# A graph layer with routed experts: two banks for the scores, the third for the norm's transposes, the gate and the counts

### What does this kernel compute?

```python
x = x + gnn(layernorm(x), adj, Wq, Wk)
x = x + ffn(layernorm(x), Wg, bg, bias, W1, b1, W2, b2)

def gnn(f, adj, Wq, Wk):
    Qn, Kn = cos_normalize(f @ Wq.T), cos_normalize(f @ Wk.T)
    att = softmax(where(adj > 0, Kn @ Qn.T, -9e15), axis=1)      # 4096 x 4096
    prop = att @ f                                               # rows without an edge keep f
    return 0.5 * prop + 0.5 * f

def ffn(x, Wg, bg, bias, W1, b1, W2, b2):                        # W1: 8 x 128 x 256, W2: 8 x 256 x 128
    topk_vals, topk_idx = top_k(x @ Wg + bg + bias, 2)
    combine = (one_hot(topk_idx, 8) * softmax(topk_vals)[..., None]).sum(1)
    h = relu(einsum('td,edh->teh', x, W1) + b1)
    return einsum('ted,te->td', einsum('teh,ehd->ted', h, W2) + b2, combine)
```

### What was edited?

Scores alternate between two banks of `ps_s`. The third, `norm_b`, takes the transposes, the gate and the counts of all chunks but the last. The waits that kept these apart from the tiles in `ps_z` go, and tiles may stand on every step. In the last pass (steps 112 to 127) the third group's tiles take steps 117 to 127 at two a step, 22 of 23, where they took nine steps and 18 tiles; the other five stood in the tail at steps 128 to 132, and now one does. One wait (`c_rd`) is added at the end of the loop, since the tail uses the third bank for tiles.

```diff
@@ -89,8 +89,6 @@
             if n0 >= C * S:
                 k = left[0] - FIRST_TILE[g]
                 take = 1 if n0 < DENSE_0 or k % 2 else 2
-            elif p in (TURN_X, GATE) or (p == COUNT and ends_group(c - 1)):
-                take = 0
             else:
                 take = rate
             at_step[n0] = left[:take]
@@ -256,6 +254,7 @@
         z_tail = [ps_s[:, 1, :], ps_s[:, 2, :]]
         d_bank = [ps_s[:, 0, :], ps_z[:]]
         gate_7 = ps_o[:, 2, 0:SUB * E_N]
+        norm_b = ps_s[:, 2, :]
         xt_ps2 = ps_t[:].bitcast(F16).rearrange("p (k h i) -> p k h i", k=PT, h=2)
 
         xs_d = [nc.dram_tensor(f"xs_rows{g}", (TILES[g] * P, 2 * D), F16, kind="Internal").ap()
@@ -631,7 +630,7 @@
                 for b in range(PAIR):
                     v = PAIR * n + b
                     act.wait_ge(s_ps, v + 1)
-                    A.activation(e_f[:, n % 2, b * CH:(b + 1) * CH], ps_s[:, v % 3, :], ACT.Exp, scale=SC).then_inc(e_ok, 1)
+                    A.activation(e_f[:, n % 2, b * CH:(b + 1) * CH], ps_s[:, v % 2, :], ACT.Exp, scale=SC).then_inc(e_ok, 1)
                 act.wait_ge(e_ok, PAIR * (n + 1))
                 A.activation(e_h[:, u], e_f[:, n % 2], ACT.Copy).then_inc(eh_ok, 1)
 
@@ -669,7 +668,7 @@
             def transposed(c):
 
                 act.wait_ge(t_ps, c + 1)
-                A.activation(x2h[:, bass.ds(c * CH, CH)], ps_z[:], ACT.Copy).then_inc(t_h, 1)
+                A.activation(x2h[:, bass.ds(c * CH, CH)], norm_b if c < LAST else ps_z[:], ACT.Copy).then_inc(t_h, 1)
 
             def gate(c):
 
@@ -747,9 +746,9 @@
                 ch = bass.ds(((n >> (S.bit_length() - 1)) & (C - 1)) * CH, CH)
                 for b in range(PAIR):
                     v = PAIR * n + b
-                    if v >= 3:
-                        pe.wait_ge(e_ok, v - 2)
-                    o = ps_s[:, v % 3, :]
+                    if v >= 2:
+                        pe.wait_ge(e_ok, v - 1)
+                    o = ps_s[:, v % 2, :]
                     j = bass.ds(p * SW + b * P, P)
 
                     for s in range(SUB):
@@ -917,26 +916,27 @@
                 pe.wait_ge(sel_ok, g + 1)
                 w = NT[g] * E_N
                 s2 = sel[:].rearrange("p t e -> p (t e)")
-                M.matmul(ps_z[:, 0:w], before[:], s2[:, 0:w], start=True, stop=False, skip_group_check=True)
+                M.matmul(norm_b[:, 0:w], before[:], s2[:, 0:w], start=True, stop=False, skip_group_check=True)
                 for t in range(1, NT[g]):
-                    M.matmul(ps_z[:, t * E_N:w], every[:], s2[:, 0:w - t * E_N], start=False, stop=False,
+                    M.matmul(norm_b[:, t * E_N:w], every[:], s2[:, 0:w - t * E_N], start=False, stop=False,
                              skip_group_check=True)
                 for t in range(NT[g]):
-                    mm = M.matmul(ps_z[:, w:w + E_N], every[:], s2[:, t * E_N:(t + 1) * E_N], start=False,
+                    mm = M.matmul(norm_b[:, w:w + E_N], every[:], s2[:, t * E_N:(t + 1) * E_N], start=False,
                                   stop=(t == NT[g] - 1), skip_group_check=True)
                 mm.then_inc(c_ps, 1)
 
             def transposes(c):
 
                 pe.wait_ge(l2_x, c + 1)
+                bank = norm_b if c < LAST else ps_z
                 for s in range(SUB):
-                    mm = M.transpose(ps_z[:, s * P:(s + 1) * P], xc[:, 0, s, :], ident[:])
+                    mm = M.transpose(bank[:, s * P:(s + 1) * P], xc[:, 0, s, :], ident[:])
                 mm.then_inc(t_ps, 1)
 
             def gate(c):
 
                 pe.wait_ge(t_l, c + 1)
-                bank = ps_z[:] if c < LAST else gate_7
+                bank = norm_b if c < LAST else gate_7
                 for s in range(SUB):
                     o = bank[:, s * E_N:(s + 1) * E_N]
                     i = bass.ds(c * CH + s * P, P)
@@ -965,23 +965,12 @@
                     pe.wait_ge(ktl_ok, C)
                 if n < C * S - 2:
                     scores(n + 2, u)
-                before_n = sum(len(tiles(i)) for i in range(n))
                 if c > 0 and p == TURN_X:
-                    pe.wait_ge(h_ok, before_n)
                     transposes(c - 1)
                 elif c > 0 and p == GATE:
-                    pe.wait_ge(h_ok, before_n)
                     gate(c - 1)
                 elif c > 0 and p == COUNT and ends_group(c - 1):
-                    pe.wait_ge(h_ok, before_n)
                     count(group_of(c - 1))
-                if tiles(n):
-                    if p == TURN_X + 1:
-                        pe.wait_ge(t_l, c)
-                    elif p == GATE + 1:
-                        pe.wait_ge(g_rd, c)
-                    elif p == COUNT + 1 and ends_group(c - 1):
-                        pe.wait_ge(c_rd, group_of(c - 1) + 1)
                 for m in tiles(n):
                     load_owner(m)
                 for i, m in enumerate(tiles(n)):
@@ -998,6 +987,7 @@
                     turn_rows(m)
 
             pe.wait_ge(e_ok, PAIR * C * S)
+            pe.wait_ge(c_rd, len(GROUPS))
             pe.wait_ge(o_free, C)
             for n in range(C * S, END):
                 if n == C * S:
@@ -1203,12 +1193,12 @@
 
                 dve.wait_ge(t_h, c + 1)
                 ch = bass.ds(c * CH, CH)
-                V.tensor_tensor(x2l[:, ch], ps_z[:], x2h[:, ch], ALU.subtract).then_inc(t_l, 1)
+                V.tensor_tensor(x2l[:, ch], norm_b if c < LAST else ps_z[:], x2h[:, ch], ALU.subtract).then_inc(t_l, 1)
 
             def read_gate(c):
 
                 dve.wait_ge(g_ps, c + 1)
-                bank = ps_z[:, 0:SUB * E_N] if c < LAST else gate_7
+                bank = norm_b[:, 0:SUB * E_N] if c < LAST else gate_7
                 V.scalar_tensor_tensor(lg[:], bank.rearrange("p (s e) -> p s e", e=E_N),
                                        1.0 / W_SCALE, gb[:, 0:1, :].broadcast_to([P, SUB, E_N]),
                                        ALU.mult, ALU.add).then_inc(g_rd, 1)
@@ -1263,7 +1253,7 @@
                     dve.wait_ge(k2_ok, 4)
                 nt, w = NT[g], NT[g] * E_N
                 dve.wait_ge(c_ps, g + 1)
-                V.tensor_tensor(over[:, :, 0:nt], ps_z[:, w:w + E_N].unsqueeze(2).broadcast_to([P, E_N, nt]),
+                V.tensor_tensor(over[:, :, 0:nt], norm_b[:, w:w + E_N].unsqueeze(2).broadcast_to([P, E_N, nt]),
                                 by_128[:, 0:nt].unsqueeze(1).broadcast_to([P, E_N, nt]), ALU.is_gt)
                 dve.drain()
                 V.tensor_reduce(used[:], over[:, :, 0:nt], AX_X, ALU.add)
@@ -1273,7 +1263,7 @@
                 V.tensor_reduce(offs[:], pairs[:], AX_X, ALU.add)
                 dve.drain()
                 V.scalar_tensor_tensor(dst_f[:, 0:nt, :], offs[:].unsqueeze(1).broadcast_to([P, nt, E_N]), float(P),
-                                       ps_z[:, 0:w].rearrange("p (t e) -> p t e", e=E_N),
+                                       norm_b[:, 0:w].rearrange("p (t e) -> p t e", e=E_N),
                                        ALU.mult, ALU.add).then_inc(c_rd, 1)
                 dve.drain()
```

### What did one profiled run look like?

One profiled execution on the slowest core, in us unless ns is written; L12 is line 12 of the kernel. 1 busy time (PEld: TensorE's weight loads), 2 busy tenths in 40 slices (PEclk: granted clock), 3 DMA queues, 4 the chain that ended last, 5 costly groups with the idle time before them and its releaser, 6 DMA issues.

```text
span 629.9 us, 18084 instructions
## 1 busy us (share of the span) xinstructions
PE 562.5 (89%) x6821; PEld 432.8 (69%) x6821; DVE 492.0 (78%) x1137; ACT 428.6 (68%) x744; POOL 203.6 (32%) x185
## 2 busy tenths in 40 slices
PE   1465699999999997999999999999999989889972
PEld 0354477777777775777777777777777767667642
DVE  4989677797588885766977897879778978776776
ACT  1468688777777775777777766777777767646751
POOL 4677200020011075000300784503007754511732
PEclk9779899999999998999999999999999999989998
DMA  9800368786435564444344565454445642222343
GB/s 244 299 1 1 122 196 258 226 261 224 142 136 181 183 219 170 172 155 156 130 176 138 168 241 187 153 164 141 174 132 169 221 142 62 66 75 81 87 122 88
DMA packets 67236, 98.59 MB, mean 157 GB/s; under 512 B 4152, under 2 KB 48976, under 8 KB 67152
## 3 DMA queue, kind: packets, MB, share of 16 engines
q1 hardware_dynamic: 58592, 87.83, 42.4%
q0 software_dynamic: 3584, 7.35, 3.8%
q10 hardware_dynamic: 4976, 2.26, 1.5%
HBM read 80.63 MB, written 16.78 MB: 155 GB/s over the span
## 4 chain that ended last, share of the span: by engine, by line
PE 49%; issue 22%; POOL 10%; DVE 9%; DVEq 4%; ACT 4%; ACTq 2%
POOL xs_rows L545 9%; PE ps_o L819 6%; PE ps_o L824 5%; PE ps_o L822 5%; PE ps_s L756 5%; PE ps_s L761 5%; PE ps_s L760 5%; PE ps_s L759 5%; PE ps_y L872 2%; PE ps_y L866 1%; DVEq L1130 1%; PE ps_z L854 1%; ACTq L594 1%; PE ps_y L873 1%; DVE noedge L1047 1%
## 5 line engine op out<-in xcount | busy, mean ns | idle before, releaser
L634 ACT ACTIVATE e_f<-ps_s 128x512 f32<-128x512 f32 x256 | 152.4, 597 | 98.7 <-PE ps_s L761 96.7
L1122 DVE TENSOR_TENSOR e_l<-e_f,e_h 128x1024 bf16<-128x1024 f32 x128 | 159.6, 1247 | 70.0 <-ACT e_h L636 65.1
L819 PE MATMUL ps_o<-xa,e_h 128*128 128x129 f16 x1024 | 181.8, 222 | 0.3
L824 PE MATMUL ps_o<-xa,e_l 128*128 128x129 f16 x1024 | 181.9, 221 | 0.0
L822 PE MATMUL ps_o<-xl,e_h 128*128 128x128 bf16 x1024 | 181.6, 220 | 0.0
L636 ACT ACTIVATE e_h<-e_f 128x1024 f16<-128x1024 f32 x128 | 135.3, 1057 | 4.0
L819 PEld LDWEIGHTS ps_o<-xa,e_h 128*128 128x128 f16 x1024 | 100.5, 98 | 7.9 <-issue 1.7
L822 PEld LDWEIGHTS ps_o<-xl,e_h 128*128 128x128 f16 x1024 | 100.9, 99 | 6.3
L545 POOL DMA_INDIRECT xs_rows<-w_in,idx x56 | 65.3, 1167 | 115.7 <-issue 115.7
L756 PE MATMUL ps_s<-mask_i,noedge 128*128 128x128 bf16 x1024 | 99.3, 220 | 3.1 <-ACT kqh L610 2.4
L824 PEld LDWEIGHTS ps_o<-xa,e_l 128*128 128x128 bf16 x1024 | 100.4, 98 | 0.0
(11 more groups left out here) (206 smaller groups left out, 1026.4 us busy)
## 6 DMA issues: line engine op xcount, KB each, us to landing
adj_in<-in_adj_dram SPq DMA_DIRECT2D x32, 2048.0 KB, 8.9
xs_rows<-xs SPq DMA_DIRECT2D x18, 256.0 KB, 9.0
xs<-xs_rows SPq DMA_DIRECT2D x18, 256.0 KB
ys_rows<-w_in SPq DMA_DIRECT2D x18, 256.0 KB, 2.6
base<-in_x_dram SPq DMA_DIRECT2D x4, 512.0 KB, 6.7
w_in<-in_L_ffn_W_dram ACTq DMA_DIRECT2D x4, 512.0 KB, 9.0
out_dram<-base SPq DMA_DIRECT2D x8, 256.0 KB, 2.9
xs_rows<-w_in,idx POOLq DMA_INDIRECT x56
```

The lines of the kernel that those rows point to most:

```text
L634: A.activation(e_f[:, n % 2, b * CH:(b + 1) * CH], ps_s[:, v % 3, :], ACT.Exp, scale=SC).then_inc(e_ok, 1)
L819: M.matmul(ps_o[:, s, 0:D + 1], e_h[:, u, w], tile(xa, j), start=(j == 0 and s % 2 == 0), stop=False, skip_group_check=True)
L824: mm = M.matmul(ps_o[:, s, 0:D + 1], e_l[:, u, w], tile(xa, j), start=False, stop=True, skip_group_check=True)
L1122: V.tensor_tensor(e_l[:, u], e_f[:, n % 2], e_h[:, u], ALU.subtract).then_inc(el_ok, 1)
```

### How fast was the old version?

| what | value |
|---|---|
| median of three runs (lowest to highest) | 630.13 us (629.45 to 632.63) |
| time of the profiled execution | 631.62 us |
| its span | 629.9 us |
| TensorE busy | 562.5 us (89%) |
| VectorE busy | 492.0 us (78%) |
| ScalarE busy | 428.6 us (68%) |
| mean of one exponential of 512 columns (L634) | 597 ns |
| TensorE busy from 280 to 320 us | 40.00 of 40.00 us |
| TensorE busy from 480 to 520 us | 38.42 of 40.00 us |
| TensorE busy from 520 to 560 us | 35.76 of 40.00 us |

### Faster or slower?

The edit cost 1.3% of the run time.

The changed kernel takes 639.61 us (638.34 to 640.27) against 630.95 us (four runs): ratio 1.0134, 95% interval 1.0111 to 1.0157, so slower by 7 to 10 us. The profiled spans are 629.9 us before and 637.7 us after.

The account below looks back on a forecast made before the run. The prediction took TensorE to bound the main loop. Gaps saved, tiles added to the loop, tail relief and a later exponential summed as -5 + 4.0 - 1.5 + 0.6, about -2 us, giving 627.9 us (624 to 632).

Parts of the forecast that it names:

- some 5 us of gaps ahead of the hidden matmuls are saved: Main loop: four TensorE gaps before hidden matmuls or behind a skipped step, 5.8 us together, vanish; 5 us counted as saved.
- four tiles move into the last pass and cost 4.0 us there: Last pass: four third-group tiles come from the tail, their projections, row transposes and hidden layer adding 4.0 us to the loop.
- the tail gives back 1.5 us, 2.6 at most: Tail, before the last chunk's transposes: four tiles fewer give back 2.6 us at most; 1.5 us counted.
- the second half of a step's scores waits for a later exponential: Scores: the wait is hidden by attend in the loop; one exponential of 0.6 us shows at the loop's start.
- a step was held to cost what TensorE needs plus its rare gaps: Main loop, 280 to 500 us: TensorE is busy practically throughout and everything waits for it, which sets each step's cost.
- The strongest way to a slower time: Tail idles at low clock, VectorE delays attend in the last pass, moved work costs 4 us: 634 us; slower given 0.12.

### Why was the prediction wrong?

The forecast was 627.9 us (624 to 632), a little faster (its terms add up to -1.9 us, so to 628.2); the kernel took 639.6, 8.7 us slower than the kernel before.

The main cause is where the routed tiles came to stand against GpSimd's scatters. At the end of a group of chunks TensorE counts the group's rows, GpSimd then sends them out with 16 indirect DMAs of about 1.2 us each, some 24 us with the gaps, and only behind these computes the reciprocal deviation of the next chunk's norm, for whose transposes TensorE waits. While the scatters ran, the kernel before gave TensorE tiles of the preceding group. Since tiles no longer skip steps, a group ends four steps earlier: in each of two passes four tiles moved away from between the counts and the transposes, three of them to ahead of the counts. So, in the first of two passes, the scatters began 5 us later (351.2 in place of 346.3 us), but TensorE came to the transposes only 1 us later (372.7 in place of 371.7 us), since the eight steps ahead of them had become 4 us shorter (25.7 in place of 29.7 us). In both passes TensorE was there before the norm, waiting 3.7 us each time. The low clock behind each wait cost some 1.7 us more: the two steps rose from 3.65 and 3.77 us to 9.21 and 9.54 us, +11.3 us together; the steps behind the second one lost another 0.8 us, by the run in which TensorE had work during the wait.

Four measurements show this. With the old placement alone put back, and the new banks kept, the kernel took 626.5 us. With the tiles still on every step but starting four steps later in the first two groups, so that they end where they used to, it took 625.7 us. With half of the scatters left out (so that half of the rows stay zero) and the changed placement kept, it took 622.3 us, and no transposes in the loop waited. With 16 matmuls put into the wait, which left the wait in place, it took 632.6 us: over three waits, of which the kernel before has one, the clock cost 7.0 us, and 4.1 us of that (1.65, 1.71 and 0.78) at the two that the change brought, a third of their 12.1 us.

Point by point:

- *That with a bank apart nothing orders tiles and transposes, so that some 5 us of gaps ahead of the hidden matmuls are saved:* right. The 5.8 us of these waits are gone from the trace. The step of the second group's first tiles fell from 5.32 to 3.55 us, and, with the old placement and the new banks, that behind the last counts from 6.75 to 4.00 us.
- *That four tiles move into the last pass and cost 4.0 us there, about as much as the gaps give back:* this fits; with four tiles more and the gaps gone, the eight steps behind the last pass's transposes took 41.63 us in place of 41.48.
- *That the tail gives back 1.5 us, 2.6 at most:* it gave 2.5 us, near the most that the rows allowed; the transposes' weights follow the norm 0.2 us behind it. The 1.1 us taken off for fewer fillers and a lower clock did not show: the transposes did take 1.06 us in place of 0.60, but the clock was low for 6.8 us in the tail of both kernels, before just ahead of the transposes and after over them.
- *That the second half of a step's scores waits for a later exponential, which attend hides in the loop and which shows as 0.6 us at its start:* the mechanism held, the size did not: two banks alone, in the kernel before, took 633.3 us, +2.3 us (1.3 to 2.7 by its interval), 1.8 us of it at the start in its profile. TensorE runs into the exponentials twice at the start, 2.98 and 1.69 us in place of 2.40 us for a copy and 0.73 us for an exponential, and the first scores behind these waits begin at 77.22 us in place of 74.57. In the loop behind there is no such wait.
- *The step that failed* is a missing one. The tiles that moved were priced in the last pass alone, into which they came from the tail. For the two groups whose tiles moved to earlier steps inside the passes the sum has no term: a step was held to cost what TensorE needs plus its rare gaps, and that these moves make new gaps was not considered. The runs show 11.3 us at the two steps in its place, and 0.8 us behind them. The trace of the kernel before held the warning: GpSimd's reciprocal deviation ended at 371.3 us, the norm at 372.4, and TensorE turned to the transposes at 373.2 with no wait; so the chain had 0.8 us of slack, against 4 us of TensorE's work taken from between the counts and the transposes; and the same chain already cost a wait of 3.8 us at 245.3 us. That wait was quoted, for the transposes' longer time behind it, but what had caused it was not followed back.
- *The strongest way to a slower time* named a tail left idle at a low clock and VectorE delaying the last pass, 634 us (the 5 us of gaps are not taken off in it). TensorE did idle more there (busy 2.87 us from 570 to 575 us), at a low clock, but the tail still became 2.5 us shorter, and the eight steps of the last pass grew by 0.15 us alone; the time was worse, by another way.

The account: +11.3 us for the two steps with waits, +2.3 us for the start, -2.2 us in the stretch between the two waits (the gap among them), -2.5 us in the tail, and +0.4 us in all else; 9.4 us. In the profiled executions the one of after had its first scores 1.6 us earlier, which leaves the 7.8 us between the spans.

Of the clock the trace shows this: after a wait of 3.71 us the four transposes took 1.11 us in place of 0.60, and the 4.8 us from their start had a granted clock of 0.64, a mixture of the level of 1.2 GHz (0.50 from 379.3 to 381.3 us) and that of 2.4 GHz (1.00 from 381.9 us on). From the start of the transposes behind the other two waits of 3.7 us, 4.8 us went at 0.50. The Trainium skill, "TensorE: Matmul & The Clock Gate", section "HAM oscillation — how this bites in real kernels", tells of the same pattern in a kernel that waits for DMA, a wait for data after which the next burst starts at the lower clock. This trace agrees (0.50 to 0.64), and with the wait filled the granted clock stayed at 1.00.

### What carries over to other kernels?

When work on the busiest engine is moved earlier, look at what it used to cover: a busy engine that shows no wait may be just in time for a chain of another engine, and the slack of that chain (here 0.8 us, though no wait showed) is to be read from the timeline before work is taken from under it. Measure a chain's cover from the point that starts it to the point that needs it: moving four tiles left the whole stretch of 31 steps as long as before (123.0 and 122.8 us), but took 4 us of it from between the counts and the transposes. A long row of DMAs issued by an engine holds up every small operation that stands behind it in that engine's order (here for some 24 us), and the one that the busiest engine needs is the one to look for.

### What did the runs show of the hardware?

A wait of 3.7 us, with the low clock behind it, cost TensorE 5.6 to 5.8 us on the step and, in two of three cases, 0.8 and 1.2 us in the steps behind. Filling it with 16 matmuls whose results nobody reads saved 7.0 us over three such waits, where 5.5 us were expected from the steps alone. The length of a gap alone did not tell what followed: a gap of 2.25 us in the kernel before left the granted clock at 1.00, while one of 2.19 us with two banks alone, and one of 2.25 us with the old placement put back, were each followed by 2 us at 0.56.
